# Router, dense halves and the clamped norm: an eight-core Mamba block on Trainium2

## The chip, the cores and the metric

The kernel runs on the 8 cores of one Trainium2 chip. Each core works on one of 8 sequences (128 tokens of 512 features), with its own copy of all weights; the cores exchange nothing. The time is the device time in microseconds of the slowest core, and the median of several runs stands for a kernel. A profiled execution gives, for each core, the span from its first to its last instruction.

## The reference, cut to what matters

```python
# x: (8, 128, 512); one sequence a core
# 1. condition: dense layer plus a routed adapter
logits = x @ Wr.T + 5 * onehot(language)           # 8 experts
gates  = softmax over the two largest logits, 0 elsewhere
h      = x @ W.T + 2 * sum_e gates[e] * (x @ A[e].T) @ B[e].T
# 2. Mamba2 mixer: h -> 18560 projected columns, convolution, scan, norm, out projection
y      = x + mamba2(h)
# 3. second condition: x2 = y @ W2.T + 0.5 * (y @ A2[label]) @ B2.T
# 4. gated feed-forward on int8 values
v      = x2 / sqrt(mean(x2**2) + 1e-6) * w
s      = max(max|v| / 127, 1e-8);  q = round(v / s)
out    = y + down(silu(gate(q) * s) * (up(q) * s))  # quantised weights and hidden values too
```

## The kernel before, in words

Every engine's program is written out by hand, one block for each engine, and semaphores tie them. The order in which an engine's instructions stand is the order in which they run.

**The head** makes h. SyncE's queue (lines 320 to 336) starts the loads in this order: `xT` (x transposed), `wlow` (all adapters' A, 256 KB, into columns 8 on of a tile of 136), the dense weight `cwt` in four slices of 256 KB, `cbt` (all B), `wdt`, then tiles of the projection weight, `wq`, of 1 MB each, with the small `cw` and `cb` behind the first of them. The router's weight `crt` comes by ScalarE's queue, and VectorE copies it into columns 0 to 7 of `wlow` (line 665). TensorE runs 26 products on a tile of ones (line 952), waits for `xT`, `wlow` and that copy, and makes logits and adapter products in one pass into 136 columns of `psS` (line 960). An outer product adds the language bias (962), 6 more products on ones follow, and then the dense layer slice by slice (`dense(k, banks)`, line 965), each slice with a semaphore of its own. VectorE and ScalarE make the two gates from the logits (671 to 687); VectorE multiplies the adapter products with the gates (689, `gated`). TensorE turns `gated` (976) in the middle of the last slice; VectorE copies it (`Hg`, 697), and `cbt` times `Hg` completes the four banks (985). The copies of these (`hT`) feed `wdt` (1080) and everything behind.

**The body** multiplies 36 tiles of `wq` with `hT` (`project`, line 991, 32 products on TensorE for one tile, six slots), with convolution, scan and out projection between them. It has no edit, apart from one copy that is moved on VectorE.

**The tail** starts with the last out projection. The result `acc` is turned into `x1t` (1146). `base` (1152) multiplies it with `c2wt`, whose first 32 columns are the selected adapter (copied by VectorE at 854, which gives `lat_put`), in two column ranges `X2_COLS` of 320 and 192 columns in two PSUM banks; `low_rank` (1160) adds the adapter. ScalarE squares each range with a running sum (626), GpSimd makes mean and the power -0.5 of it (489 to 494). VectorE weights each range by `rms_s` and takes its largest magnitude (`weighted`, 864 to 871), one range after the other, each after ScalarE's square of it. Then it makes the scale in four small steps (876 to 884): largest by 1/127; times the root and at least 1e-8; reciprocal; times the root. VectorE and ScalarE scale and round one half each of `x3` (886, 631), TensorE turns them (1185), and the feed-forward follows: gate and up products (1194), GpSimd's product (499), the down products (1214), and the output in the same two column ranges.

Of the kernel before, what the change touches and what calls it, by code (L numbers as in the profile page):

```python
# [24 lines left out]
P = 128  # L25
# [15 lines left out]
FF = 1376  # L41
# [6 lines left out]
X2_COLS = ((0, 320), (320, DM - 320))  # L48
# [8 lines left out]
WARM_START, WARM_LOAD = 26, 6  # L57
# [26 lines left out]
def build(nc, x_tok, x_t, lang_id, label_id, cond_wt, cond_rt, cond_at, cond_bt, in_wdt, in_w, conv_w, conv_b,  # L84
          dt_bias, a_log, d_col, norm_col, out_w, cond2_wt, lora_at, lora_bt, rms_w, w_gate_up, w_down, out):
    ctx = ExitStack()
    with ctx:
# [40 lines left out]
        lang_row = sb("lang_row", [1, NE + P], F32)  # L128
# [14 lines left out]
        wlow = sb("wlow", [P, KT, NE + P], F32, in_wo)  # L143
# [83 lines left out]
        cwt_loaded, cbt_loaded = [sem(f"cwt_loaded{i}") for i in range(KT)], sem("cbt_loaded")  # L227
# [8 lines left out]
        crt_put, logits_done, route, route_exp = sem("crt_put"), sem("logits_done"), sem("route"), sem("route_exp")  # L236
        gated_done, gated_turned, hg_done = sem("gated_done"), sem("gated_turned"), sem("hg_done")
# [48 lines left out]
        def _(sy):  # L286
# [34 lines left out]
            sy.dma_start(wlow[:, :, NE:], cond_at).then_inc(cat_loaded, 16)  # L321
            for k in range(KT):
                sy.dma_start(cwt[:, k, :], cond_wt[:, k, :]).then_inc(cwt_loaded[k], 16)  # L323
# [45 lines left out]
            for half in range(2):  # L369
                cols = slice(X2_COLS[half][0], sum(X2_COLS[half]))  # L370
                sy.wait_ge(out_done, half + 1)
                sy.dma_start(out[:, cols], of[:, cols]).then_inc(stored, 16)
# [4 lines left out]
        def _(pool):  # L377
# [9 lines left out]
                                    pattern=[[1, SEQ]], channel_multiplier=-1).then_inc(consts, 1)  # L387
            nc.gpsimd.memset(r_col[:, 1:2], -0.5).then_inc(consts, 1)
# [104 lines left out]
            pool.wait_ge(rmsf_done, 2)  # L493
            GP.tensor_tensor(fst[:, 2:3], fst[:, 1:2], r_col[:, 1:2], ALU.pow).then_inc(rmsf_done, 1)
# [8 lines left out]
        def _(act):  # L503
# [126 lines left out]
            act.wait_ge(norm_steps, 8)  # L630
# [13 lines left out]
        def _(dve):  # L644
            V = nc.vector
            V.memset(warm[:], 1.0).then_inc(warm_ready, 1)
            V.memset(ones[:], 1.0).then_inc(dve_consts, 1)
# [17 lines left out]
            V.tensor_copy(wlow[:, :, 0:NE], crt[:]).then_inc(crt_put, 1)  # L665
# [23 lines left out]
            V.scalar_tensor_tensor(gated[:], psS[0][:, NE:NE + P].rearrange("p (e r) -> p e r", e=NE), 2.0,  # L689
# [116 lines left out]
            for q in range(NQ):  # L806
# [44 lines left out]
            dve.wait_ge(proj_done, NBC + 2 * NQ)  # L851
            V.memset(us[:, FF:FP], 0.0)
            dve.wait_ge(lora_steps, 2 * NL - 1)
            V.tensor_copy(c2wt[:, :, 0:RL], lat_sel[:]).then_inc(lat_put, 1)
# [9 lines left out]
            def weighted(half):  # L864
                cols = slice(X2_COLS[half][0], sum(X2_COLS[half]))
                dve.wait_ge(ssqf_done, half + 1)
                at = 0 if half else RL
                V.tensor_tensor(x3[:, cols], psX[half][:, at:at + X2_COLS[half][1]], rms_s[:, cols], ALU.mult).then_inc(norm_steps, 1)
                dve.wait_ge(norm_steps, 2 * half + 1)
                V.tensor_reduce(fst[:, 10 + half:11 + half], x3[:, cols], AX.X, ALU.max, apply_absolute_value=True  # L870
                                ).then_inc(norm_steps, 1)

            for half in range(2):
                weighted(half)
# [401 lines left out]
```

## Time and profile before

| | us |
|---|---|
| median of 3 runs | 273.42 |
| the 3 runs | 275.26, 273.42, 270.88 |
| profiled execution | 273.7 |
| its span on the slowest core (core 2) | 271.7 |
| spans of the 8 cores | 267.6 to 271.7 |
| TensorE busy on core 2 | 260.0 (96%) |
| VectorE, ScalarE, GpSimd busy | 207.9, 131.9, 82.1 |

The profiled execution's time is that of its slowest core, with 2.0 us around the span. TensorE's share of 96% is a busy share of the whole span; at the two ends the share is lower, and the granted clock of TensorE was under full speed in some stretches of some cores.

### The profile page before, as it was taken

The page shows a single profiled execution, that of the slowest core. Times are in us where ns is not written, and L with a number is a line of the kernel's source. Part 1 is how long each engine was busy: PE and PEld are TensorE (multiplying, and loading weights), DVE is VectorE, ACT ScalarE, POOL GpSimd, SP SyncE. Part 2 cuts the span into 40 slices and gives each one's busy share as a digit, 9 for nine tenths or more (in the row PEclk, how much of TensorE's full clock was granted, in tenths as well). Part 3 has the DMA queues.
Part 4 walks back from the last instruction along what each step waited for, and adds up shares of the span by engine and source line. Part 5 has one row for each costly group of instructions (what it writes and reads, how often), then busy time and mean ns, then how long its engine had stood idle before and what let it go on. Part 6 is the DMA issues. An engine that isn't in the chain of part 4 may idle for free.

```text
span 271.7 us, 5051 instructions; the slowest of 8 cores (267.6 to 271.7 us)
## 1 busy us (share of the span) xinstructions
PE 260.0 (96%) x1876; PEld 205.0 (75%) x1876; DVE 207.9 (77%) x533; ACT 131.9 (49%) x273; POOL 82.1 (30%) x127
## 2 busy tenths in 40 slices
PE   6895999999999999999999999999999999999895
PEld 5785999998787778778787878787878777545344
DVE  2334499999699969878895979698969898632694
ACT  1044447785645557354726362645366356521320
POOL 2025221045434141438343232425242602200150
PEclk9998999999999999999999999999999999999999
DMA  5999999999999999999999999999999999505201
GB/s 125 295 294 342 320 343 340 342 335 346 222 310 286 355 274 344 258 358 276 340 299 340 301 331 344 321 336 296 340 278 352 321 305 226 157 0 164 88 2 39
DMA packets 31431, 74.36 MB, mean 274 GB/s; under 512 B 19747, under 2 KB 20687, under 8 KB 24623
## 3 DMA queue, kind: packets, MB, share of 16 engines
q1 hardware_dynamic: 31111, 73.82, 90.9%
q8 instruction: 15, 0.25, 0.3%
q0 software_dynamic: 144, 0.20, 0.2%
q14 instruction: 9, 0.07, 0.1%
q10 hardware_dynamic: 152, 0.02, 0.0%
HBM read 69.33 MB, written 0.37 MB: 257 GB/s over the span
## 4 chain that ended last, share of the span: by engine, by line
PE 85%; DMA 5%; DVE 4%; SPq 3%; ACT 1%; issue 1%; POOL 0%; DVEq 0%
PE psH L991 24%; PE psG L991 24%; PE psO L1069 18%; PE psY L1041 6%; DMA wq<-in_w 5%; PE psS L1020 3%; PE psT L1032 3%; PE psH L1069 3%; PE psY L1156 1%; SPq L323 1%; PE psH L1214 1%; SPq L325 1%; DVE us L903 1%; DVE fst L910 1%; PE psS L1156 0%
## 5 line engine op out<-in xcount | busy, mean ns | idle before, releaser
L991 PE MATMUL psH<-hT,wq 128*128 128x128 f32 x576 | 68.9, 279 | 2.9 <-DMA wq<-in_w 2.9
L991 PEld LDWEIGHTS psH<-hT,wq 128*128 128x128 f32 x576 | 67.4, 196 | 3.0 <-DMA wq<-in_w 3.0
L991 PE MATMUL psG<-hT,wq 128*128 128x128 f32 x576 | 69.0, 278 | 0.5 <-DMA wq<-in_w 0.5
L991 PEld LDWEIGHTS psG<-hT,wq 128*128 128x128 f32 x576 | 65.7, 192 | 3.9 <-issue 2.8
L719 DVE SCALAR_TENSOR_TENSOR cv<-psH,cw,cv 128x127 f32<-128x127 f32 (+2 forms) x216 | 56.8, 337 | 5.4 <-ACT cv L512 5.4
L512 ACT ACTIVATE cv<-psH,cb,cw 128x128 f32<-128x128 f32 x72 | 27.1, 456 | 55.4 <-PE psH L991 55.4
L1069 PE MATMUL psO<-wo,xn 128*128 128x512 f32 x112 | 51.1, 598 | 0.0
L734 DVE TENSOR_TENSOR_SCAN LM<-psS,keep_gt 128x512 f32<-128x512 f32 x32 | 37.2, 1203 | 0.0
L1069 PEld LDWEIGHTS psO<-wo,xn 128*128 128x128 f32 x112 | 20.1, 190 | 19.8 <-issue 14.5
L393 POOL TENSOR_TENSOR sq<-sq 128x256 f32<-128x256 f32 x15 | 11.8, 784 | 72.6 <-ACT sq L548 72.6
L542 ACT ACTIVATE xn<-xg,ncol 128x128 f32<-128x128 f32 x64 | 20.4, 388 | 26.4 <-DVE xg L758 26.4
L447 POOL TENSOR_SCALAR raw<-raw,finv 128x512 f32<-128x512 f32 (+1 forms) x26 | 21.7, 845 | 20.1 <-DVE finv L788 20.1
L456 POOL TENSOR_SCALAR q_raw<-raw 128x1024 bf16<-128x1024 f32 (+1 forms) x15 | 16.9, 1130 | 34.6 <-DMA guT<-q_raw 34.1
L746 DVE TENSOR_TENSOR X<-psT,dts 128x512 f32<-128x512 f32 x16 | 11.0, 689 | 20.9 <-PE psT L1032 20.9
L535 ACT ACTIVATE LM<-LM 128x512 f32<-128x512 f32 x32 | 19.3, 626 | 11.4 <-DVE LM L734 11.3
L742 DVE TENSOR_TENSOR LM<-LM,G 128x512 f32<-128x512 f32 x32 | 21.0, 699 | 1.3 <-ACT LM L535 1.3
L784 DVE TENSOR_REDUCE fmax<-raw 128x2 f32<-128x1024 f32 (+1 forms) x15 | 19.8, 1317 | 0.0
L1041 PEld LDWEIGHTS psY<-LM,X 128*64 128x64 f32 x256 | 13.6, 136 | 6.8 <-issue 5.9
L752 DVE SCALAR_TENSOR_TENSOR y<-hs,dcol,psY 128x128 f32<-128x128 f32 x64 | 17.6, 335 | 1.2 <-PE psY L1041 1.2
L1041 PE MATMUL psY<-LM,X 128*64 128x128 f32 x256 | 17.5, 279 | 0.0
L523 ACT ACTIVATE hs<-cv 128x512 f32<-128x512 f32 x20 | 12.7, 635 | 2.8 <-DVE cv L719 2.7
L1032 PEld LDWEIGHTS psT<-ident,hs 128*128 128x128 f32 x64 | 7.9, 140 | 7.3 <-issue 7.3
(218 smaller groups left out, 250.9 us busy)
## 6 DMA issues: line engine op xcount, KB each, us to landing
wq<-in_w SPq DMA_DIRECT2D x36, 1024.0 KB, 15.2
wo<-out_w SPq DMA_DIRECT2D x16, 1024.0 KB, 13.7
raw<-w_gate_up SPq DMA_DIRECT2D x11, 512.0 KB, 15.8
raw<-w_down SPq DMA_DIRECT2D x4, 704.0 KB, 15.3
gu_s<-ws_dram SPq DMA_DIRECT2D x1, 1408.0 KB, 6.1
cwt<-cond_wt SPq DMA_DIRECT2D x4, 256.0 KB, 8.2
c2wt<-cond_wt SPq DMA_DIRECT2D x1, 1024.0 KB, 7.0
guT<-q_raw SPq DMA_TRANSPOSE x22, 14.8
```

Source lines behind the costliest of these rows:

```text
L447: last = nc.gpsimd.tensor_scalar(part, part, finv[:, u % RAW_SLOTS, i:i + 1], ROUND, ALU.mult, ALU.add)
L512: A(cv[c % 2][:, i, :], psV[c][:, i * P:(i + 1) * P], ACT.Identity, bias=cb[:, n:n + 1], scale=cw[:, n, PAD:PAD + 1]).then_inc(conv_base, 1)
L535: A(part, part, ACT.Exp).then_inc(exp_done, 1)
L542: A(xn[q % 2][:, i, :], xg[q % 2][:, i, :], ACT.Copy, scale=ncol[:, QT * q + i:QT * q + i + 1]).then_inc(xn_done, 1)
L719: V.scalar_tensor_tensor(cv[c % 2][:, i, back_:SEQ], psV[c][:, i * P:i * P + SEQ - back_], cw[:, QT * c + i, k:k + 1], cv[c % 2][:, i, bac ...
L734: V.tensor_tensor_scan(LM[q % 2][:, half * QH // 2:(half + 1) * QH // 2, :].rearrange("p h t -> p (h t)"), psS[half][:], keep_gt[:].rearra ...
L742: V.tensor_tensor(LM[q % 2][:, heads, :], LM[q % 2][:, heads, :], G[:, heads, :], ALU.mult).then_inc(m_done, 1)
L752: V.scalar_tensor_tensor(y2[:, i, :], hs[(NBC + q) % 2][:, i, :], dcol[:, QT * q + i:QT * q + i + 1], psY[:, i * P:(i + 1) * P], ALU.mult, ...
L784: V.tensor_reduce(fmax[:, 0:n], data, AX.X, ALU.max, apply_absolute_value=True).then_inc(raw_stats, 1)
L991: last = M(ps[:, t * P:(t + 1) * P], wq[i % W_SLOTS][:, k, t * P:(t + 1) * P], hT[:, k, :], start=k == 0, stop=k == KT - 1)
L1041: last = M(psY[HP * (h % 2):HP * (h % 2 + 1), h // 2 * P:(h // 2 + 1) * P], X[q % 2][:, h, :], LM[q % 2][:, h, :], start=True, stop=True)
L1069: last = M(out_bank(q)[:], xn[q % 2][:, i, :], wo[q % WO_SLOTS][:, i, :], start=q % 2 == 0 and i == 0, stop=q % 2 == 1 and i == QT - 1)
```

## The change

In the head, the adapters' A has a tile of its own, `cat_`, and the router's weight is put into a tile `wide_rt` of 128 columns that VectorE fills with zeros before. The loads stand in another order: `xT`, the dense weight in two halves of 512 KB, then `cat_`, `cbt`, `wdt` as before. The logits need `xT` and `wide_rt` alone; 14 products on ones stand ahead of them and 14 behind (26 and 6 before). The adapter products stand inside the second dense half, into another bank. In the tail, the two column ranges of the second condition are 256 and 256; the output keeps 320 and 192 under the name `OUT_COLS`. VectorE weights the second range first, without waiting for ScalarE's square of it, and ScalarE's second square waits for that. GpSimd makes the power 0.5 as well, ahead of the power -0.5; the scale for rounding is the reciprocal of max(largest/127, 1e-8 * power 0.5), and the product with the power -0.5 is made later, behind the rounding. The clearing of `us` and the copy that gives `lat_put` stand ahead of the last squares' sum.

```diff
-X2_COLS = ((0, 320), (320, DM - 320))
+X2_COLS = ((0, DM // 2), (DM // 2, DM // 2))
+OUT_COLS = ((0, 320), (320, DM - 320))
-WARM_START, WARM_LOAD = 26, 6
+WARM_START, WARM_LOAD = 14, 14
...
-        wlow = sb("wlow", [P, KT, NE + P], F32, in_wo)
+        cat_ = sb("cat", [P, KT, P], F32, in_wo)
+        wide_rt = sb("wide_rt", [P, KT, P], F32, in_LM)
...
             sy.dma_start(xT[:], x_t).then_inc(x_loaded, 16)
-            sy.dma_start(wlow[:, :, NE:], cond_at).then_inc(cat_loaded, 16)
-            for k in range(KT):
-                sy.dma_start(cwt[:, k, :], cond_wt[:, k, :]).then_inc(cwt_loaded[k], 16)
+            for half in range(2):
+                ks = slice(half * KT // 2, (half + 1) * KT // 2)
+                sy.dma_start(cwt[:, ks, :], cond_wt[:, ks, :]).then_inc(cwt_loaded[half], 16)
+            sy.dma_start(cat_[:], cond_at).then_inc(cat_loaded, 16)
...
+            nc.gpsimd.memset(r_col[:, 3:4], 0.5)
             nc.gpsimd.memset(r_col[:, 1:2], -0.5).then_inc(consts, 1)
...
+            GP.tensor_tensor(fst[:, 12:13], fst[:, 1:2], r_col[:, 3:4], ALU.pow).then_inc(rmsf_done, 1)
             GP.tensor_tensor(fst[:, 2:3], fst[:, 1:2], r_col[:, 1:2], ALU.pow).then_inc(rmsf_done, 1)
...
                 act.wait_ge(x2_ready, half + 1)
+                if half:
+                    act.wait_ge(norm_steps, 1)
...
             V.memset(warm[:], 1.0).then_inc(warm_ready, 1)
+            V.memset(wide_rt[:], 0.0).then_inc(rt_zero, 1)
...
-            V.tensor_copy(wlow[:, :, 0:NE], crt[:]).then_inc(crt_put, 1)
+            dve.wait_ge(rt_zero, 1)
+            V.tensor_copy(wide_rt[:, :, 0:NE], crt[:]).then_inc(crt_put, 1)
...
-            V.scalar_tensor_tensor(gated[:], psS[0][:, NE:NE + P].rearrange("p (e r) -> p e r", e=NE), 2.0,
+            dve.wait_ge(low_done, 1)
+            V.scalar_tensor_tensor(gated[:], psS[1][:, 0:P].rearrange("p (e r) -> p e r", e=NE), 2.0,
...
+            dve.wait_ge(proj_done, NBC + 2 * NQ)
+            V.memset(us[:, FF:FP], 0.0)
+            dve.wait_ge(lora_steps, 2 * NL - 1)
+            V.tensor_copy(c2wt[:, :, 0:RL], lat_sel[:]).then_inc(lat_put, 1)
             sum_last_squares()
...
+            dve.wait_ge(x2_ready, 2)
+            weighted(1)
+            dve.wait_ge(ssqf_done, 1)
+            weighted(0)
+            dve.wait_ge(norm_steps, 1)
+            largest(1)
+            dve.wait_ge(norm_steps, 2)
+            largest(0)
             dve.wait_ge(norm_steps, 4)
             V.tensor_scalar(fst[:, 3:4], fst[:, 10:11], fst[:, 11:12], 1.0 / QMAX, ALU.max, ALU.mult).then_inc(norm_steps, 1)
...
-            V.tensor_scalar(fst[:, 5:6], fst[:, 3:4], fst[:, 2:3], 1e-8, ALU.mult, ALU.max).then_inc(norm_steps, 1)
+            V.scalar_tensor_tensor(fst[:, 13:14], fst[:, 12:13], 1e-8, fst[:, 3:4], ALU.mult, ALU.max).then_inc(norm_steps, 1)
             dve.wait_ge(norm_steps, 6)
-            V.reciprocal(fst[:, 13:14], fst[:, 5:6]).then_inc(norm_steps, 1)
+            V.reciprocal(fst[:, 4:5], fst[:, 13:14]).then_inc(norm_steps, 1)
             dve.wait_ge(norm_steps, 7)
-            V.tensor_tensor(fst[:, 4:5], fst[:, 13:14], fst[:, 2:3], ALU.mult).then_inc(norm_steps, 1)
-            dve.wait_ge(norm_steps, 8)
             V.tensor_scalar(x3[:, 0:DM // 2], x3[:, 0:DM // 2], fst[:, 4:5], ROUND, ALU.mult, ALU.add).then_inc(x3_low, 1)
+            dve.wait_ge(rmsf_done, 4)
+            V.tensor_tensor(fst[:, 5:6], fst[:, 13:14], fst[:, 2:3], ALU.mult).then_inc(norm_steps, 1)
...
             pe.wait_ge(x_loaded, 16)
-            pe.wait_ge(cat_loaded, 16)
             pe.wait_ge(crt_put, 1)
             for k in range(KT):
-                M(psS[0][:, 0:NE + P], xT[:, k, :], wlow[:, k, :], start=k == 0, stop=False)
+                M(psS[0][:, 0:P], xT[:, k, :], wide_rt[:, k, :], start=k == 0, stop=False)
...
-            def dense(k, banks):
+            def dense(half, banks):
-                pe.wait_ge(cwt_loaded[k], 16)
+                pe.wait_ge(cwt_loaded[half], 16)
                 for o in banks:
-                    M(psC[o][:, 0:SEQ], cwt[:, k, o * P:(o + 1) * P], xT[:, k, :], start=k == 0, stop=False)
+                    for k in range(half * KT // 2, (half + 1) * KT // 2):
+                        M(psC[o][:, 0:SEQ], cwt[:, k, o * P:(o + 1) * P], xT[:, k, :], start=k == 0, stop=False)
-            for k in range(KT - 1):
-                dense(k, range(KT))
-            dense(KT - 1, range(0, 2))
+            dense(0, range(KT))
+            dense(1, range(0, 1))
+            pe.wait_ge(cat_loaded, 16)
+            for k in range(KT):
+                last = M(psS[1][:, 0:P], xT[:, k, :], cat_[:, k, :], start=k == 0, stop=k == KT - 1)
+            last.then_inc(low_done, 1)
+            dense(1, range(1, 3))
             pe.wait_ge(consts, 7)
             pe.wait_ge(gated_done, 1)
             turn(psT[:, 0:SEQ], gated[:].rearrange("p e r -> p (e r)"), ident[:]).then_inc(gated_turned, 1)
-            dense(KT - 1, range(2, KT))
+            dense(1, range(3, KT))
```

## Rows read from the trace of the kernel before

**Rows 1.** Spans and mean granted TensorE clock, two of the eight cores.

```profile
core 2: 271.7 us, clock 0.994
...
core 4: 269.9 us, clock 1.000
```

**Rows 2.** TensorE in order of time, core 2: start, us, instructions [idle before <-releaser].

```profile
16.72 3.84 PE L991 MATMUL psG<-hT,wq 128*128 128x128 f32 x32 [0.49 <-DMA wq<-in_w]
23.41 5.47 PE L991 MATMUL psH<-hT,wq 128*128 128x128 f32 x32 [2.85 <-DMA wq<-in_w]
```

**Rows 3.** The chain that ended last, core 2: one later `wq` tile.

```profile
28.99 3.57 PE psH L991 x32
```

**Rows 4.** The second `wq` tile on TensorE of cores 1 and 3.

```profile
21.89 3.84 PE L991 MATMUL psH<-hT,wq 128*128 128x128 f32 x32 [1.68 <-DMA wq<-in_w]
...
20.13 3.84 PE L991 MATMUL psH<-hT,wq 128*128 128x128 f32 x32 [0.32 <-DMA wq<-in_w]
```

**Rows 5.** Issues of `cwt` and of the second `wq` tile by SyncE, core 2: start, us.

```profile
1.97 2.04 SPq L323 DMA_DIRECT2D cwt<-cond_wt  x4
...
8.84 1.91 SPq L292 DMA_DIRECT2D wq<-in_w  x3
```

**Rows 6.** DMA, core 2: us from issue to landing (`cwt`: minimum/median/maximum; `wq`: second tile).

```profile
DMA to landing us min/median/max: 5.6/8.2/8.4
...
wq<-in_w SPq DMA_DIRECT2D x1, 1024.0 KB, 14.5
```

**Rows 7.** TensorE in the head in order of time, core 2.

```profile
1.25 4.50 PE L952 MATMUL psO<-warm 128*128 128x256 bf16 x26 [1.25 <-DVE warm L646]
6.64 1.17 PE L960 MATMUL psS<-wlow,xT 128*128 128x136 f32 x8 [0.89 <-issue]
...
10.79 0.71 PE L969 MATMUL psH<-xT,cwt 128*128 128x128 f32 x4 [0.90 <-DMA cwt<-cond_wt]
...
14.15 0.71 PE L985 MATMUL psH<-Hg,cbt 128*128 128x128 f32 x4
```

**Rows 8.** VectorE in the head, core 2: router copy, and adapter products times gates.

```profile
4.63 0.18 DVE L665 COPY wlow<-crt 128x32 f32<-128x32 f32 x1 [1.38 <-DMA crt<-cond_rt]
...
10.09 0.29 DVE L689 SCALAR_TENSOR_TENSOR gated<-psS,r_gate 128x128 f32<-128x128 f32 x1
```

**Rows 9.** TensorE in order of time, core 0: the first dense products.

```profile
9.96 0.71 PE L969 MATMUL psH<-xT,cwt 128*128 128x128 f32 x4 [2.12 <-DMA cwt<-cond_wt]
```

**Rows 10.** Stretch 11 to 13 of core 0; last columns: granted clock, DMA share, GB/s.

```profile
11.00:13.00 2.00, 2.00 (x13) 2.00 (x12) 0.00 (x0) 0.00 (x0) 0.00 (x0) 0.53 1.04 417
```

**Rows 11.** The tail's norm in order of time, core 2.

```profile
251.29 0.48 PE L1163 MATMUL psS<-lbt,lowt 32*128 32x192 f32 x2
251.48 0.44 ACT L626 ACTIVATE sqx<-psY 128x320 f32<-128x320 f32 x1 [1.12 <-PE psY L1163]
...
252.11 0.49 DVE L868 TENSOR_TENSOR x<-psY,rms_s 128x320 f32<-128x320 f32 x1 [2.58 <-ACT sqx L626]
252.12 0.20 ACT L626 ACTIVATION_READ_ACCUMULATOR sqx<-psS 128x1 f32 x1
252.48 0.26 POOL L492 TENSOR_SCALAR fst<-fst 128x1 f32<-128x1 f32 x1 [0.18 <-ACT sqx L626]
...
252.82 0.55 POOL L494 TENSOR_TENSOR fst<-fst,r_col 128x1 f32<-128x1 f32 x1
253.04 0.35 DVE L868 TENSOR_TENSOR x<-psS,rms_s 128x192 f32<-128x192 f32 x1
...
254.06 0.21 DVE L880 TENSOR_SCALAR fst<-fst 128x1 f32<-128x1 f32 x1
...
254.51 0.16 DVE L884 TENSOR_TENSOR fst<-fst 128x1 f32<-128x1 f32 x1
254.70 0.51 ACT L631 ACTIVATE x<-x,fst 128x256 f32<-128x256 f32 x1 [2.38 <-DVE fst L884]
```

**Rows 12.** VectorE at the last squares, core 2.

```profile
240.51 0.42 DVE L765 TENSOR_TENSOR cv<-cv 128x256 f32<-128x256 f32 x1 [1.86 <-ACT cv L614]
```

More of the change, by code:

```diff
@@ L127, in build @@
         id_f = sb("id_f", [1, 1], F32)
-        lang_row = sb("lang_row", [1, NE + P], F32)
+        lang_row = sb("lang_row", [1, P], F32)
         wq, in_wq = region_of(lambda: [sb(f"wq{i}", [P, KT, QW], F32) for i in range(W_SLOTS)])
@@ L226, in build @@
         hpar_kept, label_ready, label_done = sem("hpar_kept"), sem("label_ready"), sem("label_done")
-        cwt_loaded, cbt_loaded = [sem(f"cwt_loaded{i}") for i in range(KT)], sem("cbt_loaded")
+        cwt_loaded, cbt_loaded = [sem(f"cwt_loaded{i}") for i in range(2)], sem("cbt_loaded")
         head_loaded, conv_loaded, par_loaded = sem("head_loaded"), sem("conv_loaded"), sem("par_loaded")
@@ L235, in build @@
         consts, dve_consts, warm_ready = sem("consts"), sem("dve_consts"), sem("warm_ready")
-        crt_put, logits_done, route, route_exp = sem("crt_put"), sem("logits_done"), sem("route"), sem("route_exp")
-        gated_done, gated_turned, hg_done = sem("gated_done"), sem("gated_turned"), sem("hg_done")
+        rt_zero, crt_put, logits_done, route, route_exp = sem("rt_zero"), sem("crt_put"), sem("logits_done"), sem("route"), sem("route_exp")
+        low_done, gated_done, gated_turned, hg_done = (sem("low_done"), sem("gated_done"), sem("gated_turned"),
+                                                       sem("hg_done"))
         h_done, h_kept = sem("h_done"), [sem(f"h_kept{i}") for i in range(2)]
@@ L369, in _ @@
             for half in range(2):
-                cols = slice(X2_COLS[half][0], sum(X2_COLS[half]))
+                cols = slice(OUT_COLS[half][0], sum(OUT_COLS[half]))
                 sy.wait_ge(out_done, half + 1)
@@ L848, in _ @@
                                        ).then_inc(acc_done, 1)
[L851 to L854, printed above, removed]
             dve.wait_ge(x1t_ready, 2)
@@ L864, in weighted, with largest @@
             def weighted(half):
-                cols = slice(X2_COLS[half][0], sum(X2_COLS[half]))
-                dve.wait_ge(ssqf_done, half + 1)
+                a, m = X2_COLS[half]
                 at = 0 if half else RL
-                V.tensor_tensor(x3[:, cols], psX[half][:, at:at + X2_COLS[half][1]], rms_s[:, cols], ALU.mult).then_inc(norm_steps, 1)
-                dve.wait_ge(norm_steps, 2 * half + 1)
-                V.tensor_reduce(fst[:, 10 + half:11 + half], x3[:, cols], AX.X, ALU.max, apply_absolute_value=True
+                V.tensor_tensor(x3[:, a:a + m], psX[half][:, at:at + m], rms_s[:, a:a + m], ALU.mult).then_inc(norm_steps, 1)
+            def largest(half):
+                a, m = X2_COLS[half]
+                V.tensor_reduce(fst[:, 10 + half:11 + half], x3[:, a:a + m], AX.X, ALU.max, apply_absolute_value=True
                                 ).then_inc(norm_steps, 1)
-            for half in range(2):
-                weighted(half)
+            dve.wait_ge(x2_ready, 2)
[6 more added lines that the diff above has]
+            largest(0)
             dve.wait_ge(norm_steps, 4)
@@ L891, in _ @@
             dve.wait_ge(ws_loaded, 32)
+            dve.wait_ge(norm_steps, 8)
             def scaled_gate(i):
@@ L934, in _ @@
             for half in range(2):
-                cols = slice(X2_COLS[half][0], sum(X2_COLS[half]))
+                cols = slice(OUT_COLS[half][0], sum(OUT_COLS[half]))
                 dve.wait_ge(down_ready, half + 1)
-                V.scalar_tensor_tensor(of[:, cols], psH[half][:, 0:X2_COLS[half][1]], fst[:, 8:9], wd_s[:, cols], ALU.mult, ALU.mult
+                V.scalar_tensor_tensor(of[:, cols], psH[half][:, 0:OUT_COLS[half][1]], fst[:, 8:9], wd_s[:, cols], ALU.mult, ALU.mult
                                        ).then_inc(scaled_out, 1)
@@ L1213, in _ @@
                     for k in range(a, b):
-                        last = M(psH[half][:, 0:X2_COLS[half][1]], q2t[:, k, :], wdT[:, k, X2_COLS[half][0]:sum(X2_COLS[half])],
+                        last = M(psH[half][:, 0:OUT_COLS[half][1]], q2t[:, k, :], wdT[:, k, OUT_COLS[half][0]:sum(OUT_COLS[half])],
                                  start=n == 0 and k == a, stop=n == 2 and k == b - 1)
```

4 lines of the change are left out of this document (2 added, 2 removed).

## The prediction

> **What bounds the kernel now.** I read the spans of the cores first. The time is that of the slowest core, core 2, and the next, core 4, is 1.8 us faster [rows 1]: what one core loses alone can be the whole kernel's loss. Then TensorE in order of time. From its second `wq` tile on it hardly waits until the tail, so a core's span is the start of that tile plus what is fixed behind it. On core 2 this tile starts at 23.41 after 2.85 us of waiting for its load, and runs 5.47 us [rows 2] where a later one takes 3.57 [rows 3]: 1.9 us more, with the clock granted at 1.2 instead of 2.4 GHz for a part of it (the mean of the whole span is 0.994 [rows 1]). On cores 1 and 3 it starts at 21.89 and 20.13, after 1.68 and 0.32 us of waiting [rows 4], and takes 3.84 with its last drain, so the clock held. The head is thus bound by what SyncE's queue delivers: the second `wq` tile is issued at 8.84 [rows 5] and takes 14.5 us [rows 6]. Behind it the body is bound by TensorE's instructions, which the change leaves alone, and the tail is one chain over all engines.
>
> **The loads.** The four `cwt` slices are issued from 1.97 on, 0.5 us apart [rows 5], and take 5.6 us at least and mostly 8.2 to 8.4 [rows 6]. So the first lands at 7.6, the others near 10.8, 11.3 and 12.0: 3.2 us from first to second, then 0.6 a slice. The stream flows at 0.6 us for 256 KB and pauses once, 2.6 us longer than it needs. No row tells why. After the change the first half stands for two slices with one load less ahead (the adapters'): 10.8 - 0.6 = 10.2; the second half 11.4; `cat_`, now behind, 12.0; `cbt`, `wdt` and `wq` keep their place in bytes. Two issues less let SyncE issue them 1 us earlier, worth nothing by itself, since the tile then waits 14.5 us in a full queue. The earlier landing of the second `wq` tile lies between 0 (same bytes) and 2.6 us (the pause goes). I take 0.6, one load's time, near the lower end: the number of loads falls by two and the adapters' runs become four times longer, but if the pause belongs to the first reads of these weights, it stays.
>
> **The head on TensorE.** A step on TensorE is 3.57/32 = 0.11 us [rows 3]. Before, only 24 dense steps are left when the second slice has landed at 10.79, and the adapter's last product starts at 14.15 [rows 7]. After, all 32 dense steps come behind 10.2, with 8 steps that are new on this path (the adapter products, before part of the 136 columns) and one turn: 16 steps to 12.0, 4 to 12.4, the adapter's 8 (its load is there at 12.0) to 13.3, 8 to 14.2, turn and 4 to 14.8, the label's 3 to 15.1. The product with the gates (0.29 us [rows 8]) lies beside the 8 steps behind it, the copy `Hg` beside the last four. So `cbt` starts at 15.1 instead of 14.15, 0.95 us later. Queued behind the new waits are, on TensorE, the turn and everything after it, and on VectorE, behind `low_done`, the label's two steps, which ran right behind 10.09 before and now run at 14.0, just ahead of their use. The first `wq` tile started 2.57 us behind `cbt`, 0.49 of it waiting [rows 2, 7]: after, 17.2, and the second could start at 20.8. Its load lands at 23.4 - 0.6 = 22.8, so the later head is hidden, by 2 us on core 2; on a core like 3 [rows 4] it is not, by some 0.7 us, which that core has to spare.
>
> The router gains nothing: its copy is done at 4.81 [rows 8], so logits could start 1.7 us before their 6.64 [rows 7], but `gated` now waits for the adapter products at 13.3 where it ran at 10.09. Clearing `wide_rt` on VectorE lies in its idle time ahead of that copy (1.38 us [rows 8]); it writes 512 columns, and a product over 320 takes 0.49 us [rows 11], so without that cover it would cost some 0.8 us, of a router chain that now ends us ahead of its use. The GpSimd constant 0.5 delays the constants by one small write, hidden likewise.
>
> **The clock.** 14 opening products leave TensorE idle earlier than 26, which ran to 5.75 [rows 7]; at their mean of 0.17 us they end at 3.7 (at half rate, 4.2), and logits start at about 4.9. Ten logit steps and 14 more products end near 7.7, and dense work starts at 10.2: a gap of 2.5 us. On core 0 a gap of 2.12 us at this place [rows 9] was followed by a granted clock of 0.53 [rows 10]; gaps of 1.68 were not [rows 4]. So this gap may drop the clock too; what that makes is a rival below. The wait for the second `wq` tile becomes 22.8 - 20.8 = 2.0 us, between the 1.68 that kept the clock and the 2.12 that did not; I take the old loss of 1.9 us as still there, and keep 1.9 for the range.
>
> **The tail.** The two column ranges hold 512 columns as before, so the last adapter product ends at about the same 251.77 [rows 11]. VectorE began weighting at 252.11, behind ScalarE's square; now it begins with the second range when that is ready, at 251.82: 0.3 us earlier. Its four wide steps take 0.49 + 0.49 + 0.35 + 0.35 before and 4 x 0.42 after, the same sum. The fourth small step goes (254.51 to 254.70: 0.19 us [rows 11]). What could be late next is GpSimd. ScalarE's second square now waits for VectorE's first product (to 252.25), takes about 0.4 + 0.2, and GpSimd's 0.26 and 0.55 [rows 11] follow: the power 0.5 at 253.8. VectorE needs it at 251.82 + 1.68 + 0.21 + gaps of 0.04 = 253.9. It fits by 0.1; at worst, with each handover 0.1 slower, 0.3 of the gain goes. The second power and the moved product end by 254.8, under the turns. So the tail gives 0.2 to 0.5; I take 0.4. The moved copy for `lat_put` falls into 1.86 us of idle time [rows 12] and frees nothing, since `x1t` was what the products waited for.
>
> **The sum** for core 2, against the profiled execution: 273.7 - 0.6 - 0.4 = 272.7, rounded with the spread of the bounds to 272.6. The execution stands 0.3 above the median shown, 273.42, well within its runs.
>
> **The rivals.**
> The pause goes (20%). If small runs or the number of loads cause it, all loads come 2.6 us earlier, `cbt` starts at 12.5 and the second `wq` tile is there at 20.8: 273.7 - 2.6 - 0.4 = 270.7, and 268.8 if the clock holds too. For it speaks that the slices behind the first flow at once; against it, that the same weights are read in the same place of the queue.
> The drop moves (20%). The 2.5 us gap puts the dense work at 1.2 GHz for a while, some 1.8 us more; then the second tile could start at 22.6, its load waits for TensorE instead, and the 1.9 us there are saved on core 2, while a core like 4 loses about 1. Core 4's span 269.9 + 1 - 0.4 gives 270.5, with 2.0 around it 272.5.
> Only the tail moves (10%): the landing is unchanged and the head is hidden: 273.3.
> Slower: the clock never rises before the first `wq` tile (7%). Place: the opening, whose products fall from 26 to 14. Price: 60 steps from the dense work to that tile (41, 3, 8 and 8), each 0.11 us dearer at half rate: 6.6 us. The first tile starts at 23.8, the second ends at 27.4 + 3.6 = 31.0 where it ended at 28.9: 273.7 + 2.1 - 0.4 = 275.4. It decides from the point where the first tile starts later than 21.7, that is with 41 or more of the 60 steps at half rate. Against it: core 0's drop [rows 10] was over after some steps. The Trainium skill says the same danger as a rule (TensorE: Matmul & The Clock Gate, What's actually happening): the slow state is the default and activity lifts it, so shorter opening work speaks against this change. By that rule, had it the whole head, the time would be the 275.4 worked out above; the trace agrees in the fall after a gap, and by its rows the rise is not in danger, so 7%.
>
> **How the numbers follow.** The forecast has 43%, the rivals 20, 20, 10 and 7. The range 270.0 to 274.4 holds the forecast with its bounds, the moved drop, the tail alone and the upper part of the first rival; it leaves out the lowest part of that (some 7%) and the slow case (7%). Within 2% (5.5 us, about what a measurement of this kernel can tell from no change) means 267.9 to 278.9: all cases lie inside. I leave 4% for faster (pause gone and clock held on every core) and 2% for slower.
>
> **What would show it.** In the changed profile: the first dense step at about 10.2 and `cbt` near 15.1 (at 12.5, the pause is gone); the second `wq` tile's start on the slowest core, with its wait and its length (3.6 or 5.5); the granted clock of the stretch 10 to 16; in the tail, the scaling of `x3` 0.4 us nearer to the last adapter product, and VectorE not waiting for GpSimd. The forecast is wrong if the slowest core's second tile is no longer the place that sets its span.

## The result, and the profile after

The changed kernel takes 294.78 us in the median of 6 runs (294.54 to 315.98), the kernel before 272.65 beside it (270.88 to 275.26, 6 runs): 1.0827 times as long, with an interval of 1.0754 to 1.09. The prediction, 272.6 with a range from 270.0 to 274.4, was wrong. A ratio leaves executions out in which one die's cores (0 to 3 or 4 to 7) ran longer at a lower clock than the other's, so this one rests on the two executions in which two cores of each die did, and for kernels that show this in nearly every execution counts stand below instead.

The profiled execution takes 294.58. First the spans of all cores, with the mean granted clock of TensorE:

```profile
core 0: 267.1 us, clock 1.000
core 1: 266.7 us, clock 1.000
core 2: 266.9 us, clock 1.000
core 3: 266.9 us, clock 1.000
core 4: 292.2 us, clock 0.896
core 5: 292.3 us, clock 0.897
core 6: 292.7 us, clock 0.896
core 7: 292.5 us, clock 0.897
```

Four cores run at full clock and are faster than before: 266.9 in the mean, where the 8 cores of before have 269.0 in the mean and 271.7 at most. The other four are 25.5 us longer at a lower clock. The page of core 6 shows when (busy shares in tenths, and the granted clock, in 40 slices of 7.3 us):

```profile
span 292.7 us, 5061 instructions; the slowest of 8 cores (266.7 to 292.7 us)
...
PE 285.1 (97%) x1878; PEld 225.5 (77%) x1880; DVE 211.7 (72%) x534; ACT 132.3 (45%) x273; POOL 83.4 (29%) x129
...
PE   8899999999999999999999999999999999999895
...
PEclk9988888888888888888888889999999999999999
```

From the third slice to the twenty-fourth the clock is lower, then full again to the end, while TensorE is as busy as before. The same by stretches on core 4 (after the length: busy us and count of PE, PEld, DVE, ACT, POOL; then the granted clock, DMA share, GB/s):

```profile
5.00:13.00 8.00, 7.64 (x63) 6.99 (x64) 2.17 (x15) 0.20 (x1) 0.00 (x0) 1.00 1.01 314
13.00:14.00 1.00, 1.00 (x9) 0.86 (x8) 0.28 (x1) 0.17 (x2) 0.00 (x0) 0.92 0.96 237
14.00:20.00 6.00, 6.00 (x47) 6.00 (x47) 2.05 (x5) 3.13 (x9) 1.73 (x4) 0.81 0.97 309
...
100.00:174.00 74.00, 74.00 (x448) 57.44 (x448) 50.45 (x124) 33.03 (x68) 25.33 (x39) 0.81 1.08 324
174.00:176.00 2.00, 2.00 (x26) 1.83 (x23) 2.00 (x2) 1.32 (x3) 0.00 (x0) 0.98 0.99 286
176.00:292.00 116.00, 111.01 (x727) 78.93 (x725) 88.67 (x208) 51.68 (x108) 32.13 (x40) 1.00 0.64 170
```

The clock is full until past 13 us, falls within the next one, and stays at 0.81 of full speed to about 174: some 160 us. This is neither of the two levels that the prediction reckoned with. TensorE in order of time on this core, start, us, instructions:

```profile
8.56 1.16 PE L987 MATMUL psH<-xT,cwt 128*128 128x128 f32 x8 [0.34 <-DMA cwt<-cond_wt]
...
15.98 4.44 PE L1013 MATMUL psG<-hT,wq 128*128 128x128 f32 x32
20.24 4.44 PE L1013 MATMUL psH<-hT,wq 128*128 128x128 f32 x32
```

A `wq` tile takes 4.26 us from start to start, where one takes 3.57 at full clock [rows 3]. Nothing waits: the same instructions take longer. On core 2, where the clock stays full, the head reads:

```profile
8.19 1.16 PE L987 MATMUL psH<-xT,cwt 128*128 128x128 f32 x8 [0.83 <-DMA cwt<-cond_wt]
...
13.33 0.71 PE L1007 MATMUL psH<-Hg,cbt 128*128 128x128 f32 x4
...
15.25 3.74 PE L1013 MATMUL psG<-hT,wq 128*128 128x128 f32 x32
18.82 3.74 PE L1013 MATMUL psH<-hT,wq 128*128 128x128 f32 x32
...
22.50 1.73 PE L1013 MATMUL psH<-hT,wq 128*128 128x128 f32 x14
...
54.42 3.81 PE L1013 MATMUL psH<-hT,wq 128*128 128x128 f32 x32 [1.60 <-DMA wq<-in_w]
```

The second `wq` tile starts at 18.82 without a wait and at full clock, where it started at 23.41 after 2.85 us and ran 5.47 [rows 2]. The third starts at 22.50; in the same view of the kernel before, core 2, it stands 6.3 us later:

```profile
28.82 3.74 PE L991 MATMUL psH<-hT,wq 128*128 128x128 f32 x32
```

Of this, 1.6 are given back at 54.42, in a wait that before had nowhere in the body of this core. The last adapter product starts at 246.69 instead of 251.29 [rows 11], 4.6 earlier, and the span is 4.8 shorter. So the change does make a core faster, and loses far more by the clock. All 8 executions of it whose cores are on record have a fall somewhere, always on **both cores of a neighbouring pair** (0-1, 2-3, 4-5, 6-7): 16 of the 32 pairs. One fallen pair sets the whole time. In the execution of 315.98 four cores have a mean clock of 0.815 to 0.821: reckoned from these means, there the low clock held for nearly all of the span.

### The profile page after: what moved, and what is told of

It reads as the page before. It is cut to its first block, busy times and chain, and to the rows that moved or that the text cites. A ratio compares the mean times of both kernels' runs of the same rounds, so it can differ in the third digit from the quotient of the medians.

```text
span 292.7 us, 5061 instructions; the slowest of 8 cores (266.7 to 292.7 us)
## 1 busy us (share of the span) xinstructions
PE 285.1 (97%) x1878; PEld 225.5 (77%) x1880; DVE 211.7 (72%) x534; ACT 132.3 (45%) x273; POOL 83.4 (29%) x129
## 4 chain that ended last, share of the span: by engine, by line
PE 91%; DVE 3%; DMA 3%; POOL 1%; issue 1%; ACT 1%; SPq 0%; DVEq 0%; POOLq 0%; ACTq 0%
PE psG L1013 26%; PE psH L1013 25%; PE psO L1091 19%; PE psY L1063 6%; PE psS L1042 3%; PE psT L1054 3%; DMA cwt<-cond_wt 3%; PE psH L1091 2%; POOL gs L505 1%; PE psY L1178 1%; PE psH L987 1%; PE psS L1178 1%; PE psH L1236 1%; DVE us L921 1%; DVE fst L928 0%
## 5 line engine op out<-in xcount | busy, mean ns | idle before, releaser
L1013 PE MATMUL psG<-hT,wq 128*128 128x128 f32 x576 | 76.8, 298 | 0.0
L1013 PE MATMUL psH<-hT,wq 128*128 128x128 f32 x576 | 76.4, 299 | 0.0
L1013 PEld LDWEIGHTS psG<-hT,wq 128*128 128x128 f32 x576 | 73.4, 211 | 3.6 <-issue 3.6
L1013 PEld LDWEIGHTS psH<-hT,wq 128*128 128x128 f32 x576 | 74.9, 214 | 0.0
L1091 PE MATMUL psO<-wo,xn 128*128 128x512 f32 x112 | 56.6, 651 | 0.0
L398 POOL TENSOR_TENSOR sq<-sq 128x256 f32<-128x256 f32 x15 | 12.8, 852 | 127.6 <-ACT sq L554 127.6
L1091 PEld LDWEIGHTS psO<-wo,xn 128*128 128x128 f32 x112 | 21.8, 206 | 22.5 <-issue 19.6
L452 POOL TENSOR_SCALAR raw<-raw,finv 128x512 f32<-128x512 f32 (+1 forms) x26 | 20.8, 809 | 18.2 <-DVE finv L799 18.2
L753 DVE TENSOR_TENSOR LM<-LM,G 128x512 f32<-128x512 f32 x32 | 23.6, 783 | 0.0
L1063 PEld LDWEIGHTS psY<-LM,X 128*64 128x64 f32 x256 | 15.0, 147 | 7.6 <-issue 6.8
L1063 PE MATMUL psY<-LM,X 128*64 128x128 f32 x256 | 19.1, 297 | 0.0
```

Source lines behind the costliest of these rows:

```text
L452: last = nc.gpsimd.tensor_scalar(part, part, finv[:, u % RAW_SLOTS, i:i + 1], ROUND, ALU.mult, ALU.add)
L753: V.tensor_tensor(LM[q % 2][:, heads, :], LM[q % 2][:, heads, :], G[:, heads, :], ALU.mult).then_inc(m_done, 1)
L1013: last = M(ps[:, t * P:(t + 1) * P], wq[i % W_SLOTS][:, k, t * P:(t + 1) * P], hT[:, k, :], start=k == 0, stop=k == KT - 1)
L1063: last = M(psY[HP * (h % 2):HP * (h % 2 + 1), h // 2 * P:(h // 2 + 1) * P], X[q % 2][:, h, :], LM[q % 2][:, h, :], start=True, stop=True)
L1091: last = M(out_bank(q)[:], xn[q % 2][:, i, :], wo[q % WO_SLOTS][:, i, :], start=q % 2 == 0 and i == 0, stop=q % 2 == 1 and i == QT - 1)
```

## The experiments

A pair counts as fallen when its mean clock is under 0.95. Counts are of pairs over all executions of a kernel that were recorded; the pairs of one execution, and the executions on one chip, are not independent, so only large differences are read. Each group of runs had a chip of its own, with the kernel before beside it; a group's chip matters, as will be seen.

**First group: which part of the change.** Three theories: the unbroken head (A), the opening products (B), the tail (C).

The tail alone: head of before, tail of after.

> The head of the kernel before with the tail of the changed one. Theory A (unbroken head: the granted clock falls to 0.81 because dense, adapter, cbt, wdt and the first wq tiles now run on all cores without a wait) and theory B (opening: 14 and 14 products on ones in place of 26 and 6) both expect no fall: granted clock of every core over 0.99, 272.3 us, that is 0.3 us under the kernel before. Theory C (the tail has a part in it) expects cores at 0.90 and 294 to 295 us.

Median 297.74; 5 of 24 pairs fallen; two executions without any fall at 273.28 and 274.02. Beside it before fell too: 4 of 28, median 296.65, three executions without a fall from 274.01 to 275.26. So the fall is not the change's own; the kernel before has it, at a lower rate, and the runs that the prediction knew had none (nor, by their times, had the other 3 of the 6 beside the first measurement of the change).

The head alone: loads, router, dense halves and adapter of after, tail of before.

> The head of the changed kernel with the tail of the kernel before. Theories A and B both expect the fall: some cores with a mean clock of 0.90 and spans of 292.5 to 293, the time 295; cores without the fall at 266.5 to 268. Theory C expects clocks over 0.99 and 269.5 us.

Median 295.57; 16 of 20 pairs. C falls.

```diff
-WARM_START, WARM_LOAD = 14, 14
+WARM_START, WARM_LOAD = 26, 6
```

> The changed kernel with 26 and 6 products on ones, as before. The loads still land the first dense half at 8 to 9 us, so everything from there on runs unbroken. Theory A expects the fall as in the changed kernel: 294 to 295 us. Theory B expects clocks over 0.99 and spans of 267 to 269, 269.5 us.

Median 294.84; 14 of 16. The same edit the other way round, on before:

```diff
-WARM_START, WARM_LOAD = 26, 6
+WARM_START, WARM_LOAD = 14, 14
```

> The kernel before with 14 products on ones ahead of the logits and 14 behind them. Waits between the dense slices and at the second wq tile stay. Theory A expects clocks over 0.99 and 272 to 273 us. Theory B expects cores at a mean clock of 0.90 and 295 to 298 us.

Median 297.57, 7 of 20, one execution without a fall at 274.59. With the old opening the new head still falls, so B isn't the cause; whether 14 and 14 add something to before (7 of 20 beside 4 of 28) these counts don't settle.

**Second group: what in the head.** Beside it before had 20 of 68 fallen, median 297.97, four executions without a fall from 272.02 to 273.6.

```diff
             pe.wait_ge(cbt_loaded, 16)
+            pe.wait_ge(w_loaded[0], 16)
```

> The changed kernel in which TensorE waits for the first wq tile's load (14.5 to 15.3 us) before the cbt products (13.3 to 14.2): a gap of about 1.5 us where the clock falls. Theory A (unbroken head) expects the fall in few pairs of neighbouring cores, about the 22% (16 of 72 pairs) that showed it with the old head; executions without a fall at 270 us. Theory D (the step up to full work after 8 us brings the fall, whatever follows) expects it as in the changed head, 68% (46 of 68 pairs), and 295 to 296 us.

Median 296.58, 19 of 28: it doesn't help. The count is the 68% of theory D, not the 22% of A. Core 0 of it, by stretches:

```profile
13.00:14.00 1.00, 1.00 (x10) 1.00 (x9) 0.59 (x4) 0.00 (x0) 0.00 (x0) 0.87 0.91 243
14.00:15.00 1.00, 0.65 (x5) 0.42 (x4) 0.06 (x2) 0.23 (x2) 0.00 (x0) 0.81 0.87 280
15.00:16.00 1.00, 0.00 (x0) 0.00 (x1) 0.12 (x1) 0.00 (x0) 0.00 (x0) 0.81 1.04 298
```

The inserted gap stands between 14.65 and 16.03 and the clock had fallen before 14. The gap came too late, and a gap behind the fall doesn't lift the clock.

Order and slices of the loads as before, TensorE's order as after:

```diff
+            sy.dma_start(cat_[:], cond_at).then_inc(cat_loaded, 16)
+            for k in range(KT):
+                sy.dma_start(cwt[:, k, :], cond_wt[:, k, :]).then_inc(cwt_loaded[k], 16)
...
-                pe.wait_ge(cwt_loaded[half], 16)
+                for k in range(half * KT // 2, (half + 1) * KT // 2):
+                    pe.wait_ge(cwt_loaded[k], 16)
```

> The changed kernel with the loads of before: adapters first, the dense weight in four slices, each half of the dense work behind two of them. Dense work starts near 10.5 us and runs unbroken from there. Theory A expects the fall in well over half of the pairs and 295 to 296 us. Theory E (it is the earlier and longer loads, not TensorE's order) expects about 22% of the pairs; executions without a fall near 271 us.

Median 296.14; 12 of 24, half: less than theory A expected and twice what E did. And before with its dense weight in two loads:

```diff
-            for k in range(KT):
-                sy.dma_start(cwt[:, k, :], cond_wt[:, k, :]).then_inc(cwt_loaded[k], 16)
+            for half in range(2):
+                ks = slice(half * KT // 2, (half + 1) * KT // 2)
+                sy.dma_start(cwt[:, ks, :], cond_wt[:, ks, :]).then_inc(cwt_loaded[half], 16)
...
-                pe.wait_ge(cwt_loaded[k], 16)
+                pe.wait_ge(cwt_loaded[k * 2 // KT], 16)
```

> The kernel before with its dense weight in two loads, nothing else changed. Waits on TensorE stay shorter or as they were. Theory A expects about 22% of the pairs with the fall. Theory E expects well over half. Executions without a fall: 271 to 273 us by both.

Median 295.67; 17 of 32. By the count theory A missed here and E came, but A had taken the waits to stay, and they did not. In both the dense work starts later and runs through from there, without the gap of 0.90 us behind the first slice that before has [rows 7], and the fall comes later too. The first dense products and a stretch of core 2 of the one, then of core 4 of the other:

```profile
11.10 1.13 PE L987 MATMUL psH<-xT,cwt 128*128 128x128 f32 x8 [2.83 <-DMA cwt<-cond_wt]
...
14.00:15.00 1.00, 1.00 (x12) 1.00 (x11) 0.39 (x3) 0.00 (x0) 0.00 (x0) 1.00 0.95 282
15.00:16.00 1.00, 1.00 (x10) 0.86 (x9) 0.46 (x2) 0.00 (x0) 0.00 (x0) 0.81 1.12 321
```

```profile
10.86 0.71 PE L970 MATMUL psH<-xT,cwt 128*128 128x128 f32 x4 [1.72 <-DMA cwt<-cond_wt]
...
14.00:15.00 1.00, 1.00 (x11) 0.88 (x9) 0.29 (x1) 0.00 (x0) 0.00 (x0) 0.97 0.99 287
15.00:16.00 1.00, 1.00 (x8) 0.98 (x8) 0.16 (x1) 0.49 (x3) 0.00 (x0) 0.81 0.93 191
```

In all these traces the fall stands about 4 to 5 us behind the first dense product (8.56 and past 13 after; 11.10 and 15; 10.86 and just under 15), wherever that is put. Over all 36 fallen cores of the seven traces that hold a fall, read in quarters of a microsecond, it is 3.9 to 5.5 us. Of the 27 pairs without a fall in these two kernels every one had a core with a mean clock under 0.998. In the profiled execution of the old loads these are cores 1 and 5, at half clock for a time behind their wait for the dense weight; core 1:

```profile
12.00:14.00 2.00, 2.00 (x11) 2.00 (x11) 0.00 (x0) 0.00 (x0) 0.00 (x0) 0.50 1.08 384
```

Its neighbour, core 0, kept full clock, and the pair did not fall: it seems to take both cores.

After without the 14 products behind the logits:

```diff
-WARM_START, WARM_LOAD = 14, 14
+WARM_START, WARM_LOAD = 14, 0
```

> The changed kernel without the 14 products on ones behind the logits: TensorE is idle from about 6 to 8.5 us, and its clock may be at 1.2 GHz when the dense work starts. Theory A (unbroken from the dense work on) expects the fall as before, 68% of the pairs. Theory D (the step up) expects it later or less often, where the dense work starts at the lower clock; executions without a fall at 269 to 270.5 us.

Median 272.18 of 12 runs, 1 of 48 pairs; 0.9986 times the undisturbed runs of before, from 0.9965 to 1.0007. Theory A missed. With TensorE idle ahead of the dense work, the first of it runs at 1.2 GHz, and the fall is all but gone. Two readings are left: the state of the clock (theory F: a core at full clock when the dense work begins falls), or the load that comes on at once.

**Third group, on a chip where before does not fall.** It has none in 124 pairs (272.17, 31 runs), so these four say what the edits cost, and little on the fall.

Before with 24 products behind the logits:

```diff
-WARM_START, WARM_LOAD = 26, 6
+WARM_START, WARM_LOAD = 26, 24
```

> The kernel before with 24 instead of 6 products on ones behind the logits, so that TensorE has no idle gap ahead of the dense work. Theory F (the clock falls to 0.81 on two neighbouring cores where both run the dense work at 2.4 GHz; a gap ahead of it, which lowers one core to 1.2 GHz, keeps the pair from it) expects more pairs with the fall than the kernel before beside it: over half, where that has 15 to 30%. Theory G (the fall hangs on the new order and loads, not on the clock at the start) expects 15 to 30% as before.

271.61, no fall in 48 pairs, ratio 0.9996 (0.9971 to 1.002).

After with two products on ones behind every group of dense products:

```diff
+                    keep_awake(2)
```

> The changed kernel with two products on ones behind every group of dense steps (16 in all, some 1.7 us). The clock stays at 2.4 GHz, the dense work has a third less density. Theory F expects the fall as in the changed kernel, in over half of the pairs, 296 to 297 us. Theory H (the share of work on real data decides) expects it in under 30% of the pairs; executions without a fall at 271 us.

272.13, 1 of 48, ratio 0.9985 (0.9952 to 1.0017).

After with the dense products on a tile of zeros, so that h lacks its dense part:

```diff
-                        M(psC[o][:, 0:SEQ], cwt[:, k, o * P:(o + 1) * P], xT[:, k, :], start=k == 0, stop=False)
+                        M(psC[o][:, 0:SEQ], nil[:], nil[:], start=k == 0, stop=False)
```

> The changed kernel whose dense products read a tile of zeros on both sides, so h lacks the dense part; waits, loads and instructions are the same. If the fall comes from the clock and the schedule alone (theory F taken literally), over half of the pairs show it at 13.5 to 14.2 us. If it comes from the electrical load of products on data (theory I), it comes later, behind the first wq tiles, or in few pairs; executions without a fall at 269 us.

270.14, 1 of 48, ratio 0.9934 (0.9911 to 0.9958). Zeros in the dense products alone do not exclude the fall.

After with its second dense half waiting for a load that comes later:

```diff
             dense(0, range(KT))
+            pe.wait_ge(wdt_loaded, 16)
             dense(1, range(0, 1))
```

> The changed kernel whose second dense half waits for the wdt load (11.4 to 12.6 us), a pause of 1 to 2 us behind the first half at 10.0 to 10.5. The clock is at 2.4 GHz on both sides of it. Theory F expects the fall in over half of the pairs, 296 to 297 us. Theory A (unbroken work up to the fall, 4 to 5 us of it) expects it in under 30% of the pairs; executions without a fall near 271 us.

270.66, no fall in 36 pairs, ratio 0.9939 (0.9914 to 0.9965). After itself was not run on this chip, so none of these rates has a control.

**Fourth group, with the control.** On this chip before has 8 of 44 fallen, median 296.74, five executions without a fall from 273.39 to 275.28. After, unchanged:

> The changed kernel itself, beside the others of this call on one chip. Where the chip shows the fall at all, theory F expects it in over half of its pairs and 294 to 296 us. Where it shows none (as the chip of the last four runs, with 0 of 124 pairs in the kernel before), every theory expects clocks over 0.99 and spans as on the cores without a fall: 266 to 268.5 us, 269 to 270 us for the execution.

294.83, 18 of 28. The cores of its profiled execution (0, 1, 2 and 4):

```profile
core 0: 292.2 us, clock 0.897
core 1: 292.5 us, clock 0.898
core 2: 267.6 us, clock 1.000
...
core 4: 292.0 us, clock 0.898
```

TensorE of its core 2:

```profile
8.70 1.16 PE L987 MATMUL psH<-xT,cwt 128*128 128x128 f32 x8 [0.26 <-DMA cwt<-cond_wt]
...
15.75 3.74 PE L1013 MATMUL psG<-hT,wq 128*128 128x128 f32 x32
```

Before with 26 and 24, now where falls occur:

> The kernel before with 24 products on ones behind the logits, again, now beside the changed kernel. If f1 shows the fall, theory F expects it here in well over the share of the kernel before (15 to 30%), theory G at that share. If f1 shows none, it tells nothing of them, and both expect 271.5 us.

Median 290.04; 5 of 24 fallen, though 17 of the 19 other pairs had both cores at a mean of 0.998 or more; without a fall 274.61 and 275.63. A full clock by itself doesn't raise the rate over that of before: theory F falls. The kept trace, of an execution without a fall, says more. TensorE of its core 0:

```profile
8.47 2.79 PE L952 MATMUL psO<-warm 128*128 128x256 bf16 x24
11.10 0.61 PE L969 MATMUL psH<-xT,cwt 128*128 128x128 f32 x4
...
17.16 3.74 PE L991 MATMUL psG<-hT,wq 128*128 128x128 f32 x32
```

On all eight cores the dense work follows the products on ones without a wait and runs through to the first `wq` tile at full clock, some 6 us, and nothing falls. So dense work without a wait is not enough either, and theory A falls as it was put. One difference is that this dense work has no wait ahead of it, where on the eight cores of the trace of after above there is one of 0.26 to 1.81 us for its weight. But in the trace of the change with 26 and 6, cores 1 and 6 fell with 0.15 us at most there, each beside a neighbour that had one, and no run tests whether it matters.

The pause between the dense halves:

> The changed kernel with the pause of 1 to 2 us between the dense halves, again, now beside the changed kernel. If f1 shows the fall, theory F expects it here in over half of the pairs, theory A in under 30%. If f1 shows none, 270.7 us as measured, 1 to 1.5 us over f1.

271.57 (271.18 to 272.12, 6 runs), **no fall in 24 pairs**, 23 of them with both cores at a mean of 0.998 or more; 0.9905 times the undisturbed runs of before (0.9869 to 0.9941). TensorE of its core 2, and two stretches:

```profile
10.71 0.61 PE L987 MATMUL psY<-xT,cwt 128*128 128x128 f32 x4
12.60 0.71 PE L987 MATMUL psH<-xT,cwt 128*128 128x128 f32 x4 [1.27 <-DMA wdt<-in_wdt]
...
17.87 3.74 PE L1014 MATMUL psG<-hT,wq 128*128 128x128 f32 x32
```

```profile
11.00:13.00 2.00, 0.73 (x6) 0.54 (x6) 0.00 (x0) 0.00 (x0) 0.00 (x0) 1.00 1.12 380
13.00:14.00 1.00, 1.00 (x11) 1.00 (x11) 0.00 (x0) 0.00 (x0) 0.00 (x0) 1.00 0.90 295
```

One wait of 1.27 us here (1.13 to 1.49 on the eight cores), two microseconds into the dense work, is the whole edit against a kernel with 18 of 28 fallen; theory A forecast it and F did not, though the work behind the pause runs on unbroken at full clock. The first `wq` tile starts at 17.87, 2.1 behind the 15.75 of core 2 in the trace of after above, 0.6 of it from a later first load (9.27 for 8.70), and the core's span of 267.9 is 0.3 longer than that core's.

After with 14 and 0 once more:

> The changed kernel without products on ones behind the logits, again, now beside the changed kernel. If f1 shows the fall, theory F expects it here in under 10% of the pairs (1 of 48 before) and 272 us. If f1 shows none, 272 us, 2 to 3 us over f1, from the dense work at 1.2 GHz.

271.58 (271.11 to 272.84), no fall in 24 pairs; 0.9902 (0.9867 to 0.9938). Core 0:

```profile
9.00:11.00 2.00, 2.00 (x10) 2.00 (x11) 0.00 (x0) 0.00 (x0) 0.00 (x0) 0.50 1.09 425
...
13.00:15.00 2.00, 2.00 (x13) 2.00 (x12) 0.00 (x0) 0.00 (x0) 0.00 (x0) 0.62 0.91 283
```

The dense work goes through without a gap, but at half the clock. What this and the pause have in common is less work on TensorE in those first microseconds; that this is the cause is argued, not shown.

**Fifth group: how short a pause will do?** Again the chip showed no fall with before (0 of 92, 270.65).

```diff
+            pe.wait_ge(cbt_loaded, 16)
             dense(1, range(0, 1))
```

> The changed kernel whose second dense half waits for the cbt load (10.8 to 11.5 us) instead of the wdt load (11.4 to 12.6): a pause about 0.7 us shorter than in e12 and f3. Theory A (4 to 5 us of unbroken dense work on two neighbouring cores bring the fall) expects no or few falls as long as a pause remains on most cores, and 270.5 to 271 us. If the length of the pause matters, the fall comes back in a part of the pairs, between 0 of 60 (e12, f3) and over half (the changed kernel).

269.64 of 12 runs (269.19 to 316.15), ratio 0.9953 (0.9918 to 0.9987). The pause is 0.56 us on core 2. One execution had two pairs fallen, at 316.15: a shorter pause doesn't exclude the fall, and whether the longer one does better no run on this chip says.

> The changed kernel with two products on ones behind every group of dense steps, again: e10 ran where no kernel showed the fall. TensorE has no pause, but a third of its time in the block goes to products on ones. Theory A in the sense of no pause expects the fall in over half of the pairs where the chip shows it; theory H (a lighter load suffices, a pause is not needed) expects under 15%. Executions without a fall: 272 us.

270.72, no fall in 48 pairs, ratio 0.9994 (0.9965 to 1.0024). Whether lighter dense work keeps the clock as a pause does stays open, for want of a chip with falls.

**Together.** The new head unbroken and kept awake (after in two groups, the head alone, 26 and 6) has 64 of 96 pairs fallen; the old head (before, the tail alone, 14 and 14, on the three chips where before fell) 44 of 184. The version to keep is after with the pause: no fall in 60 pairs on two chips, of which only the 24 of the fourth group have a control that falls, and 0.6% and 0.95% ahead of undisturbed runs of before, by the two ratios above.

## Why the prediction was wrong

**The step that failed** is the clock, and with it the sentence "all cases lie inside" 267.9 to 278.9. The prediction asked only whether TensorE would be idle long enough to drop to 1.2 GHz, and put the work itself at nothing. In the changed head, which starts the dense work at full clock and runs on, it goes with a fall to 0.81 in 16 of 32 pairs, and a fallen core loses 25.5 us. No rival held a lower clock that comes from work; the slower rival, too few opening products, had another mechanism and 275.4. What could be read: [rows 1] and the three times show no fall, so its rate and price were not to be had from that execution. The Trainium skill has the rule (TensorE: Matmul & The Clock Gate, Seeing it yourself): once three cores of a die run dense matmuls, the whole die goes to 13/16 of full clock within about 5 to 20 us and stays there while the load lasts. The 0.81 agrees with it. It should have been a rival, since all eight cores run dense products, in both kernels; that the trace of before spoke against it (0.994 at least) was a reason for a small chance, not for none. Two things differ from the rule here: in the fourth group's control, pairs 0-1 and 4-5 fell and core 2 on the same die kept full clock, so it was not the whole die, and the clock is back at 1.00 from 176 on with TensorE busy for 111 of 116 us, so it ended under load.

**The price** by rows: 160 us at 0.81 do the work of 130, some 30 us if TensorE were always the bound; 25.5 were measured.

**The loads** were mis-sized. The forecast took them 0.6 us earlier, first dense step 10.2; it came at 8.19 on core 2 and 8.56 on core 4. The rival "the pause goes" had the size, and it was weighed at 20%. It put `cbt` at 12.5 and the second tile's load at 20.8; the first stood at 13.33 and the tile started at 18.82 unwaited, a `wq` tile of 3.57 behind the first. Against the reason for the low end, that the pause belongs to the first reads of these weights: those reads are still there, and the loads come early all the same. Which of fewer loads, longer runs and the new order did it no run separates.

**The head on TensorE.** From the first dense step to `cbt` 4.9 us were predicted, 5.14 measured: right, though `cbt` came earlier than before, not 0.95 later, as the start had moved. The gap of 2.5 us ahead of the dense work was 0.83 on core 2 and 0.34 on core 4, because the load came early, so the 1.2 GHz drop of that rival didn't occur there.

**The body** was held to be untouched. On core 2 it has the new wait of 1.60 us at 54.42: a head that is 6.3 us ahead overtakes the load stream later.

**The tail.** From the end of the last adapter product to the scaling of `x3`: 2.93 us before (251.29 + 0.48 to 254.70, [rows 11]) and 2.61 after (247.28 to 249.89), 0.3 instead of 0.4 gained. In order of time on core 2:

```profile
246.69 0.59 PE L1185 MATMUL psS<-lbt,lowt 32*128 32x256 f32 x2
...
247.39 0.42 DVE L878 TENSOR_TENSOR x<-psS,rms_s 128x256 f32<-128x256 f32 x1 [2.77 <-PE psS L1185]
...
248.84 0.55 POOL L499 TENSOR_TENSOR fst<-fst,r_col 128x1 f32<-128x1 f32 x1
...
249.50 0.16 DVE L897 SCALAR_TENSOR_TENSOR fst<-fst 128x1 f32<-128x1 f32 x1 [0.46 <-POOL fst L499]
...
249.89 0.51 ACT L639 ACTIVATE x<-x,fst 128x256 f32<-128x256 f32 x1 [1.51 <-DVE fst L899]
```

VectorE does wait for GpSimd's power, by 0.46, where the prediction let it fit by 0.1. GpSimd was about as late as reckoned, its power ready 2.1 us behind the product for a reckoned 2.0; VectorE was early, its four wide steps running from 247.39 to about 248.8, 1.4 us instead of the 1.68 of the sum.

**Without the fall** the change would be worth some 2.5 us against the 272.65: cores of 265.7 to 268.1 with 2.0 around the slowest make 270.1, an estimate from the spans of its unfallen cores, as no execution of after had none. That is the first rival's 270.7, which the range held.

**What stays open:** why a pair falls at all (no trace shows current or voltage); why two chips show none with before in 124 and 92 pairs; whether zeros or lighter dense work make it rarer where it is frequent; and why the work that runs unbroken behind the pause, before's own behind its gap, and that of before with 26 and 24, falls less or not. What in the new head raises the rate is thus narrowed to the start of the dense work, and not explained.

## What to carry to other kernels

Ahead of closing a gap on TensorE at the start of a kernel that runs on all cores, look at the granted clock of every core over many executions, and of both kernels: one fallen pair mostly costs some 25 us here, some ten times what the change would be worth without it. A short wait on a load that comes anyway, two microseconds into the first dense work, cost an undisturbed core some 0.3 us here and goes with no fall in 24 pairs. And one profiled execution with a full clock says that there was no fall, not that there can't be.

## What the runs showed of the hardware

TensorE's granted clock has a third level here, 0.81 of full speed. It comes on both cores of a neighbouring pair, never on one alone in the 244 executions recorded; 3.9 to 5.5 us behind the first dense product on the 36 fallen cores of the traces, all of which are back at full clock by 173 to 176 us. It lasts some 160 us, through a gap of 1.4 us on TensorE too: an estimate from spans and mean clocks gives 155 to 167 us for 153 of the 166 fallen pairs, and 78 to 309 us for the others. Its rate differs between the chips: before has 0 of 124 and 0 of 92 pairs on two, and 4 of 28, 20 of 68 and 8 of 44 on three. A wait of 1.27 us between two groups of dense products (0 of 24 pairs), or their start at 1.2 GHz (0 of 24, and 1 of 48), goes with no or hardly a fall, where the same work unbroken at full clock has 18 of 28 on the chip of the two counts of 24. But the dense work of before, unbroken at full clock behind 24 products on ones, has 5 of 24 on that chip, so neither the clock nor the want of a wait is enough alone.
